# Token attention on one Trainium2 core: GpSimd's part moved to VectorE, and PSUM used as one ring of jobs

### What does this kernel compute?

```python
xn = x / jnp.maximum(jnp.linalg.norm(x, axis=-1, keepdims=True), 1e-12)
sim = jnp.einsum('bnd,bmd->bnm', xn, xn) / TEMP
sim = jax.nn.softmax(sim, axis=-1)
sim = sim + jax.nn.softmax(sim, axis=-2)
x_neg = jnp.einsum('bnm,bmd->bnd', sim, x)
y = x - SCALE * x_neg
```

### Which lines change?

All work of token attention but some fills and one scaling of each image's tokens leaves GpSimd. The tiles of PSUM form one ring of three (later two, then three again) through which similarity groups of sums and of probabilities pass in one list of jobs. VectorE makes the widened weights in one pass of 3136 columns, and for each pair of tiles the inverse of their sums and the scaled tokens; it does all additions of the sums. The fp32 product reads the tokens from b_u_sc directly. There are three b_prob and four b_wid buffers instead of two and three, and the fp16 products trail the probabilities by three tiles instead of two. The sum of the scaled tokens is taken once for each image. Groups of sums are at most 960 columns wide instead of 1024.

```diff
+S_WIDE = 960
...
+ADDS = [s for s in range(NS) if 0 < S_GROUPS[s][0] < TILES - 1]
...
+P_BUFS, W_BUFS = 3, 4
...
+JOBS = [("s", 0, s) for s in range(NS)] + [("r", 0, 0)] + [("s", 1, s) for s in range(EARLY)]
+_slots = S_END * NGR
+for _q in range(TILES * NGR):
+    JOBS.append(("p", _q // NGR, _q % NGR))
+    if _q < _slots:
+        JOBS += [("s", 1, s) for s in range(EARLY + (NS - EARLY) * _q // _slots, EARLY + (NS - EARLY) * (_q + 1) // _slots)]
+    if _q == NGR * (TILES - 1) + 1:
+        JOBS.append(("r", 1, 0))
+SECOND = len(JOBS)
+JOBS += [("p", q // NGR, q % NGR) for q in range(TILES * NGR, IMAGES * TILES * NGR)]
+JOB = {job: j for j, job in enumerate(JOBS)}
+LATE_RING = JOB["p", TILES + 4, 0]
+def ring_of(j):
+    if j < SECOND:
+        return j % 3
+    return (j - SECOND) % 2 if j < LATE_RING else (0, 1, 3)[(j - LATE_RING) % 3]
...
+def weight_groups(n):
+    t = n % TILES
+    return [n] if t == TILES - 1 else [n - 1, n] if t % 2 else []
+def weights_through(n):
+    return sum(bool(weight_groups(k)) for k in range(n + 1)) + (not weight_groups(n))
...
-        def add_later(eng, engine, i, s):
+        def add_later(eng, i, s):
             t, _, c0, _ = S_GROUPS[s]
             lo, w = later_columns(s)
-            new, total = e[(i * NS + s) % RING][:, lo - c0:lo - c0 + w], e_sum[engine][:, lo:lo + w]
-            eng.wait_ge(s_exp, i * NS + s + 1)
-            if adds_through(i, engine, t - 1) > 0:
-                eng.wait_ge(added[engine], adds_through(i, engine, t - 1))
-            if i == 0 and t >= MERGE:
-                eng.wait_ge(merged, 1)
-            eng.tensor_tensor(total, new, total, ALU.add).then_inc(added[engine], 1)
...
-            def mix(i, t, piece):
-                n = i * TILES + t
+            def mix(n, k):
+                i, t = divmod(n, TILES)
                 m = rows_of(t)
-                k = piece % 2
-                if piece == 0:
-                    pe.wait_ge(ut_done, n + 1)
-                    pe.wait_ge(p_exp, (n + 1) * NGR)
+                if k == 0:
+                    pe.wait_ge(u_done, i + 1)
+                    pe.wait_ge(job_out, job_done("p", n, NGR - 1))
                     if t == 0 and i:
-                        pe.wait_ge(rt_ev, i + 1)
-                if piece == 2:
-                    pe.wait_ge(w_done, 2 * n + 2)
-                    pe.wait_ge(z_done, n + 1)
-                lhs, rhs = (u_t[n % 3], prob[n % 2]) if piece < 2 else (z16[n % 3], wid[n % 3])
+                        pe.wait_ge(job_out, max(j for j in range(SECOND) if ring_of(j) == 2) + 1)
                 for q in range(4):
                     n0 = (4 * k + q) * CH
-                    end = pe.matmul(y_banks[i][q * C:(q + 1) * C, k, 0:CH], lhs[0:m, :], rhs[0:m, n0:n0 + CH],
-                                    start=t == 0 and piece < 2, stop=t == TILES - 1 and piece >= 2)
-                if piece == 1:
+                    end = pe.matmul(y_banks[i][q * C:(q + 1) * C, k, 0:CH], u_sc[0:m, i, t, :], prob[n % P_BUFS][0:m, n0:n0 + CH],
+                                    start=t == 0, stop=False)
+                if k == 1:
                     end.then_inc(f_mm, 1)
-                if piece == 3:
-                    end.then_inc(y_mm, 1)
+            def mix_wide(n):
+                i, t = divmod(n, TILES)
+                m = rows_of(t)
+                pe.wait_ge(z_done, weights_through(n))
+                for k in range(2):
+                    for q in range(4):
+                        n0 = (4 * k + q) * CH
+                        end = pe.matmul(y_banks[i][q * C:(q + 1) * C, k, 0:CH], z16[0:m, n % 6, :], wid[n % W_BUFS][0:m, n0:n0 + CH],
+                                        start=False, stop=t == TILES - 1)
+                end.then_inc(y_mm, 1)
             def sum_z(i):
-                pe.wait_ge(pl, 2 * TILES * (i + 1))
-                pe.matmul(y_banks[i][:, 0, CH:CH + 1], z_sum[:, i].rearrange("p q c -> p (q c)"), ones[:], start=True, stop=True).then_inc(z_mm, 1)
+                last = TILES - 1
+                pe.wait_ge(zs_done, i + 1)
+                for q in range(4):
+                    out = y_banks[i][q * C:(q + 1) * C, 0, CH:CH + 1]
+                    pe.matmul(out, z_sum[:, i], ones[:], start=True, stop=False)
+                    end = pe.matmul(out, u_sc[0:TAIL, i, last, :], over[0:TAIL, i * TILES + last:i * TILES + last + 1], start=False, stop=True)
+                end.then_inc(z_mm, 1)
...
+            for j in range(JOB["p", 0, 0], len(JOBS)):
+                kind, n, c = JOBS[j]
+                if SECOND > j and ring_of(j) == COL_RING and summed < TILES and kind != "r":
+                    free_ring(j)
+                    at = TILES if kind == "p" and n > S_END + 1 else next(S_GROUPS[JOBS[k][2]][0] for k in range(j, 0, -1) if JOBS[k][0] == "s") - COL_LAG
+                    for t in range(summed, max(summed, at)):
+                        column_sums(1, t)
+                    summed = max(summed, at)
+                run(j)
+                if kind != "p":
+                    continue
+                if c in (1, 2) and n >= 1:
+                    mix(n - 1, c - 1)
+                if c == 3 and n >= 3:
+                    mix_wide(n - 3)
+                    if n - 3 == TILES - 1:
+                        sum_z(0)
+            last = IMAGES * TILES - 1
+            mix_wide(last - 2)
+            mix(last, 0)
+            mix(last, 1)
+            mix_wide(last - 1)
+            mix_wide(last)
             sum_z(IMAGES - 1)
...
+            def probabilities(n, c):
+                m = rows_of(n % TILES)
+                if c == 0 and n >= P_BUFS:
+                    act.wait_ge(f_mm, n - P_BUFS + 1)
+                    act.wait_ge(w_done, n - P_BUFS + 1)
+                act.activation(prob[n % P_BUFS][0:m, c * GR:(c + 1) * GR].rearrange("p (a n) -> p a n", a=2),
+                               ring[ring_of(JOB["p", n, c])][0:m, :, 0:CH], ACT.Exp, scale=2 / XSCALE ** 2).then_inc(job_out, 1)
...
-            def invert(n):
-                dve.wait_ge(c_done, n + 1)
-                dve.reciprocal(over[n % 2][0:rows_of(n % TILES)], second[0:rows_of(n % TILES)]).then_inc(over_done, 1)
-            for i in range(IMAGES):
-                for t in range(TILES):
-                    n = i * TILES + t
-                    m = rows_of(t)
-                    def adds(c):
-                        if i == 0:
-                            for s in S_AT[n * NGR + c]:
-                                if s in adds_of(1, "dve"):
-                                    add_later(dve, "dve", 1, s)
-                    if n >= 3:
-                        dve.wait_ge(y_mm, n - 2)
-                    for h in range(2):
-                        dve.wait_ge(p_exp, n * NGR + 2 * h + 2)
-                        s = slice(h * N // 2, (h + 1) * N // 2)
-                        dve.scalar_tensor_tensor(wid[n % 3][0:m, s], prob[n % 2][0:m, s], PSCALE * C1 / C2, prob[n % 2][0:m, s],
-                                                 ALU.add, ALU.mult, accum_out=w_sum[n % 2][0:m, h:h + 1]).then_inc(w_done, 1)
-                        if h == 0:
-                            if n:
-                                invert(n - 1)
-                            for c in range(2):
-                                adds(c)
-                    for c in range(2, NGR):
-                        adds(c)
-            invert(IMAGES * TILES - 1)
+            def widen(n):
+                m = rows_of(n % TILES)
+                dve.wait_ge(job_out, job_done("p", n, NGR - 1))
+                if n >= W_BUFS:
+                    dve.wait_ge(y_mm, n - W_BUFS + 1)
+                p = prob[n % P_BUFS][0:m]
+                dve.scalar_tensor_tensor(wid[n % W_BUFS][0:m], p, PSCALE * C1 / C2, p, ALU.add, ALU.mult,
+                                         accum_out=w_sum[0:m, n:n + 1]).then_inc(w_done, 1)
+            def invert(tiles):
+                n0, n1 = tiles[0], tiles[-1] + 1
+                m, k = rows_of(tiles[0] % TILES), weights_through(tiles[-1])
+                i, t0 = divmod(n0, TILES)
+                dve.wait_ge(w_done, n1)
+                dve.tensor_scalar(c_sum[0:m, n0:n1], w_sum[0:m, n0:n1], N * WSCALE, 1 / PSCALE, ALU.add, ALU.mult).then_inc(c_done, 1)
+                dve.wait_ge(c_done, k)
+                dve.reciprocal(over[0:m, n0:n1], c_sum[0:m, n0:n1]).then_inc(over_done, 1)
+                dve.wait_ge(over_done, k)
+                dve.wait_ge(u_done, i + 1)
+                if n0 >= 6:
+                    dve.wait_ge(y_mm, n1 - 6)
+                for n in tiles:
+                    end = dve.tensor_scalar(z16[0:m, n % 6, :], u_sc[0:m, i, n % TILES, :], over[0:m, n:n + 1], None, ALU.mult)
+                end.then_inc(z_done, 1)
+            def sum_weights(i):
+                n0, n1 = i * TILES, (i + 1) * TILES - 1
+                if i:
+                    dve.wait_ge(zs_done, i)
```

(172 more changed lines are left out.)

122 lines of the change are left out of this document (37 added, 85 removed).

### What does the profiler show before the change?

The page is one execution under the profiler, slowest core; times in us unless marked ns, Lnnn a source line. Parts: engine busy times, 40 slices in busy tenths (PEclk is TensorE's granted clock), DMA queues, the critical chain, the costliest instruction groups (busy, mean ns, idle before and its releaser), DMA issues. The chain is left out here.

```text
span 612.0 us, 8843 instructions; the slowest of 8 cores (592.4 to 612.0 us)
## 1 busy us (share of the span) xinstructions
PE 450.3 (74%) x3258; PEld 219.4 (36%) x3258; DVE 382.6 (63%) x537; ACT 353.3 (58%) x622; POOL 357.7 (58%) x395
## 2 busy tenths in 40 slices
PE   0399999952897868887887788788777777650676
PEld 0277777731545532222232233122111111130354
DVE  4754773527378936677676765677777777558251
ACT  2246884346696778957486564766666666412520
POOL 2362221101146802999999997798888888846100
PEclk9996995555755556978598796998999999955556
DMA  4000000000000000000000000001000000000001
GB/s 133 0 2 2 1 1 1 1 1 0 2 1 1 1 2 1 1 0 2 1 0 2 1 0 2 2 3 26 1 1 1 1 2 1 1 26 0 1 1 54
DMA packets 2159, 4.25 MB, mean 7 GB/s; under 512 B 595, under 2 KB 1349, under 8 KB 2118
## 3 DMA queue, kind: packets, MB, share of 16 engines
q1 hardware_dynamic: 1558, 2.84, 1.6%
q10 hardware_dynamic: 560, 0.86, 0.5%
HBM read 2.04 MB, written 0.82 MB: 5 GB/s over the span
## 5 line engine op out<-in xcount | busy, mean ns | idle before, releaser
L1041 ACT ACTIVATE b_prob<-b_ps_p 128x784 f32<-128x784 f32 (+1 forms) x200 | 159.2, 824 | 99.8 <-PE b_ps_p L869 95.8
L1086 DVE SCALAR_TENSOR_TENSOR b_wid<-b_prob 128x1568 f16<-128x1568 f32 (+1 forms) x100 | 183.1, 1851 | 25.8 <-ACT b_prob L1041 25.8
L869 PE MATMUL b_ps_p<-right,left 99*128 99x392 f16 (+8 forms) x471 | 133.7, 386 | 6.8 <-ACT b_prob L1041 4.4
L1123 POOL TENSOR_SCALAR b_z<-b_u_t,b_over 128x32 f16<-128x32 f32 (+1 forms) x50 | 126.2, 2524 | 18.6 <-DVE b_over L1067 17.8
L869 PEld LDWEIGHTS b_ps_p<-right,left 99*128 99x128 f16 (+2 forms) x471 | 40.0, 115 | 104.6 <-ACT b_prob L1041 59.4
L809 DVE TENSOR_TENSOR b_e_sum_dve<-b_e,b_e_sum_dve 128x832 f32<-128x832 f32 (+11 forms) x60 | 65.8, 1121 | 13.6 <-ACT b_e L992 11.7
L809 POOL TENSOR_TENSOR b_e_sum_pool<-b_e,b_e_sum_pool 128x704 f32<-128x704 f32 (+9 forms) x28 | 52.9, 1898 | 20.6 <-ACT b_e L992 20.4
L230 POOL TENSOR_TENSOR a_prob<-a_prob,a_peak 98x784 f32<-98x784 f32 x16 | 24.0, 1501 | 69.3 <-DVE a_peak L560 69.2
L920 PE MATMUL b_ps_y<-b_prob,b_u_t 128*32 128x392 f32 (+1 forms) x400 | 53.3, 610 | 10.4 <-POOL b_u_t L1143 10.4
L1067 DVE RECIPROCAL b_over<-b_second 128x1 f32<-128x1 f32 (+1 forms) x50 | 8.2, 164 | 78.1 <-POOL b_second L1116 78.0
L869 PE MATMUL b_ps_r<-right,left 96*128 96x416 f16 (+8 forms) x127 | 43.4, 428 | 10.0 <-ACT b_e L992 6.8
(11 more groups left out here) (308 smaller groups left out, 684.4 us busy)
## 6 DMA issues: line engine op xcount, KB each, us to landing
a_x_cm<-x SPq DMA_DIRECT2D x1, 784.0 KB, 6.7
y_cm<-y_out SPq DMA_DIRECT2D x6, 98.0 KB, 2.3
w_sb<-w SPq DMA_DIRECT2D x2, 256.0 KB
out<-d_o_all SPq DMA_DIRECT2D x1, 512.0 KB, 2.7
pack<-c_pack ACTq DMA_DIRECT2D x1, 505.0 KB, 8.8
out<-d_o_all SPq DMA_DIRECT2D x1, 288.0 KB, 3.0
y_cm<-y_out ACTq DMA_DIRECT2D x2, 98.0 KB, 3.0
right<-b_r_row SPq DMA_DIRECT2D x6, 6.2 KB
```

Source lines behind the costliest of these rows:

```text
L869: end = pe.matmul(out[:, a, :], left[i][0:rows, t * 128:t * 128 + m], right[i][0:rows, n0 + a * h:n0 + (a + 1) * h], start=True, stop=True)
L1041: act.activation(prob[n % 2][0:m, c * GR:(c + 1) * GR].rearrange("p (a n) -> p a n", a=2), ps_p[c % 2][0:m, :, 0:CH], ACT.Exp, scale=2 / X ...
L1086: dve.scalar_tensor_tensor(wid[n % 3][0:m, s], prob[n % 2][0:m, s], PSCALE * C1 / C2, prob[n % 2][0:m, s], ALU.add, ALU.mult, accum_out=w_ ...
L1123: pool.tensor_scalar(z16[n % 3][0:m], u_t[n % 3][0:m], over[n % 2][0:m], PSCALE, ALU.mult, ALU.mult).then_inc(z_done, 1)
```

### How long did it take before?

| | before |
|---|---|
| median of 3 runs | 613.03 us (611.6 to 615.71) |
| profiled execution, span of its slowest core | 612.0 us (other cores from 592.4 us) |
| TensorE matmuls busy | 450.3 us, 74% |
| VectorE busy | 382.6 us, 63% |
| GpSimd busy | 357.7 us, 58% |
| ScalarE busy | 353.3 us, 58% |
| first and last probability tile (line 1041) start | 228.2 and 528.9 us |

### What was expected?

The prediction took the second image to be bound by a loop through GpSimd. From 613 us it took 23 (second image) and 12 (first image), added 1 (end), about 579, plus a few for clock: 583 us, range 566 to 604.

### Did it help?

Run time went down by 10.5%.

The kernel after takes 547.94 us (547.54 to 549.65 over 6 runs) against 612.96 us before (610.95 to 615.71 over 6 runs). The ratio is 0.895, with a 95% interval of 0.890 to 0.901: 65 us faster, and the prediction's range of 566 to 604 us did not reach so far. The ratio is taken from the executions in which neither half of the chip's cores lagged behind the other at a lower clock, so it isn't exactly the quotient of the medians.

A forecast was written before the change was run, and what follows sets the result against it.

The forecast's parts named there:

- The loop in the second image: Second image's tiles: without GpSimd in the loop a tile takes 4.2 us instead of 5.13, saving about 23 us.
- the allowance on top: Second image, per tile: 4.2 us expected, above TensorE's about 3.9 and VectorE's about 3.4 plus 0.4.
- The first image: First image's tiles, about 165 us: half of TensorE's 16.7 idle us in 100 is regained, about 12 us.
- The first sums: First sums stage, before the first image's tiles: led by ScalarE, stays nearly as it is, no gain counted.
- The clock: Whole kernel: a denser TensorE loses some clock, a few microseconds added to about 579 us, giving 583.
- the strongest counter-case: Second image: TensorE at 1.2 GHz for half the work, 19 us lost, about 620 us; slower by over 1% 0.07.
- The end: End of the kernel: the chains for the weights cost a microsecond more.

### Why was the prediction wrong in its size?

The main cause of the outcome is that GpSimd and VectorE held each other up, and that TensorE, in program order, stood behind the victim. With GpSimd taken out of token attention and the order, buffers and passes kept as before, the kernel took 569.5 us, 44 of the 65 us. With only the 50 small scalings given back to GpSimd in the kernel after, it took 579.7 us in one run, and the second image's tiles took 126.6 us, as before the change, in place of 97.8. The 44 us hold one more effect that no run parts from it: with a single array for the additions the column matmuls halve (the matmuls with ones that add it up over the partitions), in the first image from 16.1 to 9.0 us of TensorE. The remaining 21.5 us come with the new order, that is one ring of PSUM jobs, the single pass, one inverse for two tiles and deeper buffers; in the first image about half of what it brings goes with a higher granted clock.

Point by point:

- **The loop in the second image: right, a little short.** It was said that GpSimd's 3.38 us scaling paces a tile at 5.13 us, and that TensorE and VectorE would leave 4.2, a gain of 23 us. Measured are 3.76 us a tile and 28.5 us. VectorE's work was well counted, 3.4 us for the pass and 0.4 for the rest, TensorE's 3.9 a little high; what was mis-sized is the allowance on top, 0.3 to 0.4 us. In the kernel after VectorE and TensorE run there without gaps (64.06 and 65.00 us busy of 65).
- **The first image: wrong, and the largest miss, 12 us forecast and 31.8 measured.** The step was to give back half of TensorE's idle 16.7 us in 100, and nothing else. The idle time did halve, from 33.0 to 16.3 us of the stage. But the other 15 us, which the sum left at nothing, are TensorE's own busy time, which fell from 142.8 to 127.7 us. It took TensorE's 83 busy us as fixed, although they were measured at a clock of 0.82 and held the column matmuls, whose halving was named and not priced: they went from 16.1 to 8.4 us (core 7), and the clock of the stage from between 0.82 and 0.86 to between 0.85 and 0.90. With the additions alone moved to VectorE the stage fell from 175.8 to 157.3 us, TensorE's busy time by 12 and its idle time by 6; with the scaling and the inverse alone moved it fell to 165.1, nearly all of it idle time. The collisions were there to be read as well: VectorE's 1568-column passes took 1.93 us on average in that stage against 1.78 in the second image, and GpSimd's addition into b_z_sum 1.14 us against 0.52.
- **The first sums: wrong, forecast unchanged, measured 9.7 us shorter.** The step was "led by ScalarE and stays nearly as it is". ScalarE led, but lost 10.2 us on TensorE, which had stood before column matmuls until additions were done that took VectorE up to 2.90 us beside GpSimd's and 1.02 without. With only the additions moved to VectorE, which also took the column matmuls from 17.8 to 12.1 us, the stage took 57.2 us, 7.6 less, and this wait 2.9.
- **The clock: wrong in its sign.** A few microseconds were added for a denser TensorE, and the strongest counter-case, 620 us, was a fall to 1.2 GHz for half the second image. The clock of the second image was 0.96 to 1.00 after, against 0.97 to 0.99 before, with TensorE 97 of 98 us busy, and in the first it was 0.85 to 0.90 after, against 0.82 to 0.86. In the runs here it didn't follow TensorE's busy share.
- **The end: longer, as said, by 1.7 us where 1 was forecast.** From the last exponential to the output's, it grew from 9.9 to 11.6 us (529.7 to 539.6, and 460.7 to 472.3): the sum of the scaled tokens (0.95 and 1.47 us), a last pass of 3.41 us and its chain stand alone there.

The collision was seen once, where it closed a loop, and priced there. That it also lengthens VectorE's two-input instructions in stages where neither engine shows a long wait was in the same trace and wasn't counted. In the first image it can explain the idle time that went, and not TensorE's shorter busy time.

### What carries over to other kernels?

Compare the mean duration of one instruction in stages with and without a busy neighbour before taking busy time for work: here a 0.29 us scaling filled 3.38 us, and an addition of 1.02 us up to 2.90. And look behind a mean: 1937 ns was three additions of 1.03 and three of 2.8 to 2.9. TensorE's busy time isn't fixed either: it fell from 450.3 to 431.3 us with the column matmuls and the clock. Work shared out from VectorE to GpSimd can cost more than it saves; 49 additions took VectorE less time alone (40.7 us) than 34 of them beside GpSimd (42.0). A tiny instruction on the slower of two such engines, with an in-order TensorE behind it, can set the pace of the whole ring.

### What was not expected of the hardware?

A GpSimd instruction that waits for VectorE isn't let in between two passes that follow each other without a gap. The scaling at 480.54 us of the kernel before outlasted the pass that had begun before it and the whole of the next one: 3.38 us for two passes of 1.78. At 414.25, where the next pass came 0.5 us after the first had ended, the scaling took 1.74.

The granted clock of the first image's stage differs by core and kernel, with the same TensorE work: in the kernel with GpSimd removed and the old order 0.79 to 0.81 on most cores and 0.87 on two, the stage taking 160 to 164 or 156 us; in the kernel after 0.85 to 0.90. In the second image it was 0.85 to 0.89 with the scaling back on GpSimd (TensorE busy for 106 of 127 us, its longest stops 4.5 us), 0.97 to 0.99 in the kernel before (97 of 126 us, longest stops 1.7 us) and 0.96 to 1.00 in the kernel after (97 of 98). So it was low where TensorE stood long at a time, not where it stood most in all. What sets it stays open.
